# First attention layer of a two-layer gated block: transposes four steps behind the scores, maximum first in every step, slots of the 16 steps laid out anew

**Trace summary.** How to read it: one execution, slowest core, us unless ns; L and a number is a source line. 1 busy time by engine, 2 the same in 40 slices (tenths; PEclk the granted TensorE clock), 3 DMA queues, 4 the chain that set the end, 5 groups by cost and what they waited for, 6 DMA issues and landing times. The chain is left out here.

```text
span 4052.0 us, 88614 instructions
## 1 busy us (share of the span) xinstructions
PE 3547.0 (88%) x30931; PEld 3045.4 (75%) x30931; DVE 2509.2 (62%) x6703; ACT 2722.3 (67%) x6945; POOL 1581.5 (39%) x1904
## 2 busy tenths in 40 slices
PE   6888888888888857659999999999999986977989
PEld 5777777777777743448888888888888865976989
DVE  4656665666666548955555555565555546689766
ACT  5777777777777738636666666666666652487767
POOL 3666666666666632113333333333333330000000
PEclk8999999999999978979999999999999997999999
DMA  2000010001001012430000000001000004432333
GB/s 72 25 30 28 28 41 27 28 30 38 28 28 38 19 40 73 139 103 27 28 27 27 27 27 27 27 30 35 31 27 27 22 19 151 157 110 84 115 106 119
DMA packets 178714, 209.35 MB, mean 52 GB/s; under 512 B 13153, under 2 KB 151137, under 8 KB 178274
## 3 DMA queue, kind: packets, MB, share of 16 engines
q1 hardware_dynamic: 178274, 203.68, 15.7%
HBM read 133.37 MB, written 70.25 MB: 50 GB/s over the span
## 5 line engine op out<-in xcount | busy, mean ns | idle before, releaser
L1109 POOL TENSOR_TENSOR a_probs<-a_exps,a_inv_sums 128x512 f32<-128x512 f32 x512 | 535.4, 1046 | 802.9 <-DVE a_inv_sums L1082 798.4
L677 POOL TENSOR_TENSOR a_probs<-a_exps,a_inv_sums 128x512 f32<-128x512 f32 x512 | 532.3, 1040 | 437.3 <-DVE a_inv_sums L640 402.1
L987 ACT ACTIVATE a_exps<-a_ps_scores,a_minus_max 128x256 f32<-128x256 f32 x1024 | 480.2, 480 | 181.0 <-DVE a_minus_max L1065 181.0
L534 ACT ACTIVATE a_exps<-a_scores_masked,a_minus_max 128x256 f32<-128x256 f32 x1024 | 515.1, 508 | 114.6 <-DVE a_minus_max L621 113.3
L973 ACT COPY a_pT<-a_ps_pT 128x512 f32<-128x512 f32 x512 | 301.9, 590 | 293.0 <-PE a_ps_pT L928 288.5
L621 DVE CUSTOM_DVE_ANT_0 a_scores_masked<-a_ps_scores,a_minus_mask 128x256 f32<-128x256 f32 x1024 | 389.3, 417 | 104.6 <-PE a_ps_scores L409 74.0
L528 ACT COPY a_pT<-a_ps_pT 128x512 f32<-128x512 f32 x512 | 297.5, 581 | 185.3 <-PE a_ps_pT L444 185.0
L444 PE MATMUL a_ps_pT<-c_ident,a_probs 128*128 128x128 f32 x2048 | 332.9, 286 | 71.4 <-POOL a_probs L677 71.4
L928 PE MATMUL a_ps_pT<-c_ident,a_probs 128*128 128x128 f32 x2048 | 323.2, 280 | 33.9 <-ACT a_pT L973 33.8
L1065 DVE TENSOR_REDUCE a_minus_max<-a_ps_scores 128x2 f32<-128x512 f32 x512 | 344.2, 677 | 4.3 <-PE a_ps_scores L893 3.0
L444 PEld LDWEIGHTS a_ps_pT<-c_ident,a_probs 128*128 128x128 f32 x2048 | 226.1, 143 | 145.4 <-POOL a_probs L677 92.4
(11 more groups left out here) (347 smaller groups left out, 12353.8 us busy)
## 6 DMA issues: line engine op xcount, KB each, us to landing
a_ctx<-in_ctx SPq DMA_DIRECT2D x64, 256.0 KB, 3.3
x<-a_x_new SPq DMA_DIRECT2D x64, 256.0 KB, 2.1
xn<-a_xn_new SPq DMA_DIRECT2D x64, 256.0 KB, 2.1
f1u_xT_hi<-xT_dram SPq DMA_DIRECT2D x64, 256.0 KB, 2.7
f1u_xT_lo<-xT_dram SPq DMA_DIRECT2D x64, 256.0 KB, 3.0
a_x<-in_x SPq DMA_DIRECT2D x32, 256.0 KB, 3.7
a_x_res<-in_x SPq DMA_DIRECT2D x32, 256.0 KB, 3.0
f0u_xn<-xn SPq DMA_DIRECT2D x16, 512.0 KB, 3.9
```

The costliest lines, as they stand in the source:

```text
L534: nc.scalar.activation(exps[:, s % EB, qt, :], scores_masked[:, s % MB, qt, :], ACT.Exp, bias=minus_max[:, s % SB, qt:qt + 1], scale=-1.0, ...
L677: nc.gpsimd.tensor_tensor(probs[:, r % PB], exps[:, r % EB], inv_sums[:, r % SB, :].unsqueeze(2).broadcast_to([P, TT, S]), ALU.mult).then_ ...
L987: nc.scalar.activation(exps[:, s % EB, qt, :], ps_scores[s % SC][:, qt, :], ACT.Exp, bias=minus_max[:, s % SB, qt:qt + 1], scale=1.0, accu ...
L1109: nc.gpsimd.tensor_tensor(probs[:, r % PB], exps[:, r % EB], inv_sums[:, r % SB, :].unsqueeze(2).broadcast_to([P, TT, S]), ALU.mult).then_ ...
```

**Old kernel.**

| | before |
|---|---|
| median of 3 runs | 4058.07 us |
| the profiled execution | 4053.79 us |
| its span | 4052.0 us |
| TensorE busy (weight loads) | 3547.0 us, 88% (3045.4 us, 75%) |
| ScalarE busy | 2722.3 us, 67% |
| VectorE busy | 2509.2 us, 62% |
| GpSimd busy | 1581.5 us, 39% |

**Computes.**

```python
scale = jnp.sqrt(jnp.float32(DH))
qh = (q @ Wq).reshape(B, S, H, DH).transpose(0, 2, 1, 3)
kh = (k @ Wk).reshape(B, S, H, DH).transpose(0, 2, 1, 3)
vh = (v @ Wv).reshape(B, S, H, DH).transpose(0, 2, 1, 3)
score = jnp.einsum('bhqd,bhkd->bhqk', qh, kh) / scale + mask
attn = jax.nn.softmax(score, axis=-1)
z = jnp.einsum('bhqk,bhkd->bhqd', attn, vh)
z = z.transpose(0, 2, 1, 3).reshape(B, S, D)
z = z @ Wd
x = layernorm(z, g1, be1) + q
ff = jax.nn.relu(x @ W1 + b1) @ W2 + b2
return layernorm(ff + x, g2, be2)
...
x = x + jnp.tanh(g_xattn[0]) * _L0_xattn_ref(_layernorm(x, axis=-1), ctx_1024, ctx_1024, _lenS2, mask_1x1xSxS2_ff0, ...)
x = x + jnp.tanh(g_ffn[0]) * _L0_ffn_ref(_layernorm(x, axis=-1), ...)
x = x + jnp.tanh(g_xattn[1]) * _L1_xattn_ref(_layernorm(x, axis=-1), ctx_1024, ctx_1024, ...)
x = x + jnp.tanh(g_ffn[1]) * _L1_ffn_ref(_layernorm(x, axis=-1), ...)
```

**Patch.** Scores stay where they are. The transposes of a head come four steps behind its scores (LAG = 4) instead of three, and z follows one step later too. There are four buffers of exponentials instead of two, six of probabilities instead of four, and the transposed probabilities lie in a ring of 12 heads instead of two halves of 8. VectorE takes the maximum first in every step. The granules have new slots and banks; Y is cut into four granules instead of two. be1 is added to the normalized x ahead of time instead of to x5. The last layer norm and the store of a batch come one round later, so the loop has one more round at its end. Cut to its core:

```diff
-    EB, PB, SB, MB, ZB = 2, 4, 4, 4, 2
+    EB, PB, SB, MB, RING = 4, 6, 4, 4, 12
     SC = 2
-
-    granules = [(0, "H2", -2, 0), (1, "H3", -2, 1), (2, "CT", 1, 2), (3, "Y", -2, 0), (4, "XT", 1, 1), (5, "Y", -2, 0),
-                (6, "O", -1, 2), (8, "K", 1, 0), (9, "Q", 1, 1), (10, "V", 1, 2), (12, "X5", -1, 0), (14, "H0", -1, 1),
-                (15, "H1", -1, 2)]
-    LN_X, LN_O, LN_Y, LN_OUT = (12, 13, 13), (7, 8, 8), (6, 7, 7), (13, 14, 14)
-    MUL_G2, MUL_G1, ADD_BE1, ADD_XN, ADD_BE2, ADD_B2, MAXIMUM = 8, 9, 10, 11, 12, 15, 15
+    LAG = 4
+
+    granules = [(0, "H1", -2, 1), (1, "H2", -2, 0), (2, "H3", -2, 1), (3, "CT", 1, 2), (3, "Y", -2, 0), (4, "Y", -2, 0),
+                (5, "XT", 1, 1), (6, "Y", -2, 0), (7, "O", -1, 2), (8, "Y", -2, 0), (9, "Q", 1, 1), (11, "K", 1, 0),
+                (13, "X5", -1, 2), (14, "V", 1, 0), (15, "H0", -1, 1)]
+    LN_X, LN_O, LN_Y, LN_OUT = (11, 12, 13), (8, 9, 9), (9, 13, 15), (2, 3, 5)
+    MUL_G2, BE1_XN, MUL_G1, ADD_XN, ADD_BE2, ADD_B2, MAXIMUM = 0, 7, 10, 11, 1, 14, 6
...
-        pT = t.sb("pT", [P, ZB, TT, HPT, S])
+        pT = t.sb("pT", [P, RING, TT, S])
...
-                        c = slice(part * P, (part + 1) * P)
-                        for g in range(FT // 2):
+                        tt, pair = part // 2, part % 2
+                        c = slice(tt * P, (tt + 1) * P)
+                        for g in (2 * pair, 2 * pair + 1):
                             pe.wait_ge(done[f"H{g}"], at(1, 1))
-                            last = matmul_split(nc, out[:, part * D:(part + 1) * D],
+                            last = matmul_split(nc, out[:, tt * D:(tt + 1) * D],
                                                 [((hT[0][:, k, c], hT[1][:, k, c]), (w2[0][:, k, :], w2[1][:, k, :]))
                                                  for k in (2 * g, 2 * g + 1)], start=g == 0, stop=g == FT // 2 - 1)
...
                         if b.on(0) and s % 2 == 0:
                             pair_scores(b, s)
-                        exists, r = step(b, s - 5)
+                        exists, r = step(b, s - LAG - 2)
                         if exists and r % HPT == HPT - 1:
-                            z, off = r // HPT, -1 if s < 5 else 0
-                            pe.wait_ge(pT_done, b.at()(STEPS, s - 5 + 1))
+                            z, off = r // HPT, -1 if s < LAG + 2 else 0
+                            first = STEPS * b.n + s - LAG - 2 - (HPT - 1)
+                            pe.wait_ge(pT_done, b.at()(STEPS, s - LAG - 2 + 1))
...
-                                            pT[:, z % ZB, kt, half * ROWS + row, :], start=kt == 0 and half == 0,
+                                            pT[:, (first + half * ROWS + row) % RING, kt, :], start=kt == 0 and half == 0,
...
-                        exists, r = step(b, s - 3)
+                        exists, r = step(b, s - LAG)
                         if exists:
-                            pe.wait_ge(probs_done, b.at()(STEPS, s - 3 + 1))
-
-                            pe.wait_ge(pT_done, b.at()(STEPS, s - 4))
+                            held = (STEPS * b.n + s - LAG) % PB
+                            pe.wait_ge(probs_done, b.at()(STEPS, s - LAG + 1))
+
+                            pe.wait_ge(pT_done, b.at()(STEPS, s - LAG - 1))
                             for kt in range(TT):
                                 for qt in range(TT):
                                     last = nc.tensor.transpose(ps_pT[r % 2][:, kt, qt, :],
-                                                               probs[:, r % PB, qt, kt * P:(kt + 1) * P], ident[:])
+                                                               probs[:, held, qt, kt * P:(kt + 1) * P], ident[:])
...
+                            head = STEPS * b.n + s - LAG
+                            act.wait_ge(pT_full, b.at()(STEPS, s - LAG + 1))
+                            if head >= RING and (head - RING) % HPT == 0:
+                                act.wait_ge(z_full, (head - RING) // HPT + 2)
+                            nc.scalar.copy(pT[:, head % RING], ps_pT[r % 2][:].rearrange("p k q c -> p k (q c)")).then_inc(pT_done, 1)
...
-                        if s % 2:
-                            maximum(b, s)
+                        maximum(b, s)
                         for slot, m, off in outlets:
                             if slot == s and b.on(off) and m not in ("O", "Y"):
                                 outlet(b, m, off)
-                        if s % 2 == 0:
-                            maximum(b, s)
                         exists, r = step(b, s - 1)
...
-                            nc.gpsimd.tensor_tensor(probs[:, r % PB], exps[:, r % EB],
+                            nc.gpsimd.tensor_tensor(probs[:, (STEPS * b.n + s - 1) % PB], exps[:, r % EB],
...
+                        if s == BE1_XN and b.on(1):
+                            pool.wait_ge(full["XT"], b.at(1)(1, 1))
+                            held = xn[:, b.batch(1) % 3]
+                            nc.gpsimd.tensor_tensor(held, held, row("be1"), ALU.add).then_inc(xn_be1_done, 1)
...
-                        if s == ADD_BE1 and b.on(-1):
-                            pool.wait_ge(x5_step, b.at(-1)(2, 1))
-                            nc.gpsimd.tensor_tensor(x5[:], x5[:], row("be1"), ALU.add).then_inc(x5_step, 1)
                         if s == ADD_XN and b.on(-1):
-                            pool.wait_ge(x5_step, b.at(-1)(2, 2))
+                            pool.wait_ge(x5_step, b.at(-1)(1, 1))
+                            pool.wait_ge(xn_be1_done, b.at(-1)(1, 1))
                             nc.gpsimd.tensor_tensor(x5[:], x5[:], xn[:, b.batch(-1) % 3], ALU.add).then_inc(x5_done, 1)
...
-                run_unrolled(body, -2, 2)
+                run_unrolled(body, -2, 3)
```

More of the change, by code:

```diff
@@ L270, in masked_attention @@
          x_new_done, absmax_step, wait_carried, xn_new_normal, x5_normal, x5_step, x5_done, x5_b2_done,
-         y_normal, y_step, y_done, zeroed) = (t.loop_sem(x) for x in (
+         y_normal, y_step, y_done, zeroed, xn_be1_done) = (t.loop_sem(x) for x in (
              "xn_done", "scores_full", "max_done", "exp_done", "inv_done", "probs_done", "pT_full", "pT_done", "z_full",
              "z_hi_done", "z_done", "x_new_done", "absmax_step", "wait_carried", "xn_new_normal",
-             "x5_normal", "x5_step", "x5_done", "x5_b2_done", "y_normal", "y_step", "y_done", "zeroed"))
+             "x5_normal", "x5_step", "x5_done", "x5_b2_done", "y_normal", "y_step", "y_done", "zeroed", "xn_be1_done"))
         t.prime()
@@ L296, in body @@
                         sp.dma_start(x[:, b.par()], x_tiles[b.batch(2)]).then_inc(x_loaded[b.par()], 16)
[L297 to L305, removed]
-                run_unrolled(body, -2, 2)
+                    if b.on(-3):
+                        par = b.par(-3)
+                        sp.wait_ge(x_new_done, b.at(-3)(1, 1))
+                        sp.dma_start(x_out_tiles[b.batch(-3)], x_new[:, par]).then_inc(x_stored[par], 16)
+                        sp.wait_ge(xn_new_normal, b.at(-3)(TT, TT))
+                        sp.dma_start(xn_out_tiles[b.batch(-3)], xn_new[:, par]).then_inc(xn_stored[par], 16)
+                    if b.on(-1):
+                        sp.wait_ge(x_new_done, b.at(-3)(1, 1))
+                        sp.dma_start(x_res[:, b.par(-1)], x_tiles[b.batch(-1)]).then_inc(res_loaded[b.par(-1)], 16)
+                run_unrolled(body, -2, 3)
                 for par in range(2):
@@ L501, in background @@
                         normalize(b, 2, 0, xn[:, b.batch(2) % 3], x[:, b.par(2)], xn_done)
[L502 to L506, removed]
+                    if s == LN_OUT[2] and b.on(-3):
+                        par = b.par(-3)
+                        act.wait_ge(xn_stored[par], b.alternate(-3)(0))
+                        act.wait_ge(absmax_step, b.at(-5)(2, 1))
+                        normalize(b, -3, 3, xn_new[:, par], x_new[:, par], xn_new_normal)
                 def body(b):
@@ L512, in body @@
                                 outlet(b, m, off)
-                        exists, r = step(b, s - 6)
+                        exists, r = step(b, s - LAG - 3)
                         if exists and r % HPT == HPT - 1:
-                            z, off = r // HPT, -1 if s < 6 else 0
+                            z, off = r // HPT, -1 if s < LAG + 3 else 0
                             act.wait_ge(z_full, b.at(off)(ZT, z + 1))
@@ L593, in background @@
                         statistics(b, 2, 0, x[:, b.par(2)])
[L594 to L598, removed]
+                    if s == LN_OUT[0] and b.on(-3):
+                        par, at = b.par(-3), b.at(-3)
+                        dve.wait_ge(res_loaded[par], b.alternate(-3)(16))
+                        dve.wait_ge(x_stored[par], b.alternate(-3)(0))
                         dve.wait_ge(y_done, at(1, 1))
@@ L602, in background @@
                         dve.wait_ge(x_new_done, at(1, 1))
```

(30 more changed lines are left out.)

**After the run.** Faster: a run takes 1.8% less time than it did.

The changed kernel takes 3988.69 us (median of 4 runs, 3980.03 to 3991.76) against 4058.65 us (4 runs, 4056.99 to 4061.81): 70 us less, a ratio of 0.982 with a 95% interval of 0.9806 to 0.9833. The forecast was 3962 us.

A forecast was written before the change was run, and what follows sets the result against it. The prediction took the first attention layer to be bound by TensorE plus its waits. 3.1 us less waiting per batch, 99 us over 32, and 3 us more drain gave 4058 - 99 + 3 = 3962 us, 3915 to 4025 in 8 of 10 cases.

The forecast's parts named there:

- 99 - 0 - 3 = 96 us: Whole kernel: 99 us less waiting over 32 batches, no change in busy time, 3 us added for the drain.
- The sum of the waits: First attention layer, TensorE: all waits together become 2.4 us per batch instead of 5.5, 3.1 us less.
- The 5.5: TensorE's waits per batch before: 2.3 us for probabilities, 2.0 for the maximum, 1.2 for x5, read between 300 and 1447 us.
- waiting for probabilities: TensorE's transposes waiting for GpSimd's probabilities: 0.6 of 2.3 us per batch is left.
- 1.2 for the maximum: TensorE's scores waiting for VectorE's maximum: 1.2 of 2.0 us per batch is left, as score banks stay two.
- 0.1 for x5: TensorE's x5 transpose waiting for GpSimd: 0.1 of 1.2 us per batch is left, with one addition less ahead.
- H1 behind H0: TensorE, H1 following H0 in one bank, H0's outlet behind a maximum: a new wait of 0.5 us per batch.
- Busy time taken as constant: TensorE in the first attention: no matmul removed, so busy time was left at 38.5 us per batch.
- The start and the drain: End of the loop: a further round but nearly the same chain, 3 us added; nothing added for the start.
- the added step of distance: Transposes a step later behind six probability buffers give GpSimd one more step: their wait falls from 2.3 to 0.6 us per batch.
- the maximum ahead of the outlets: VectorE's maximum no longer queues behind ScalarE's high halves: the scores' wait falls from 2.0 to 1.2 us per batch.
- The way to slower: H1 behind H0 and VectorE's maximum-first queue hold TensorE up 1 us more per batch: 4090 us; slower has chance 0.05.

**Why the prediction was right in direction and range and 27 us too low.**

**The main cause.** The change makes the kernel 70 us faster because TensorE, which bounds the first attention and works in order, waits less. From the first exponential of the layer to the last, before, after, and after with the hidden product H0 moved out of the PSUM bank of H1:

```profile
41.40:1447.40 1406.00, 1244.25 (x12126) 1077.78 (x12123) 847.73 (x3555) 1071.50 (x3169) 913.81 (x1178) 0.98 0.09 29
45.80:1368.30 1322.50, 1257.59 (x12102) 1086.34 (x12103) 833.27 (x3552) 1077.18 (x3162) 907.98 (x1172) 0.98 0.10 31
45.40:1310.60 1265.20, 1236.33 (x12102) 1071.62 (x12103) 833.46 (x3552) 1070.28 (x3162) 907.46 (x1172) 0.99 0.10 32
```

TensorE's idle time fell from 161.8 (1406.0 less 1244.3) to 64.9 us over the 32 batches, 97 us. The waits for GpSimd's probabilities, for VectorE's maximum and for x5, which made 159.5 of the 161.8 us, shrank to 9.3 us. A good quarter of the gain was given back: TensorE's busy time rose by 13 us, and the start, the drain and the way to the second attention grew by 13.5 us. 97 - 13 - 13.5 = 70 us. The forecast had 99 - 0 - 3 = 96 us: its error is nearly all in the last two terms.

**The sum of the waits: right, its terms not.** The prediction took the waits from 5.5 to 2.4 us per batch, 3.1 less; measured over the 32 batches are 5.05 and 2.03 us, 3.0 less. That the difference came out is luck. The 5.5 was too high: the rows that it was read from ran to 1500 us, past the last exponential at 1447 us, and held one wait of 8.9 us for x5 that belongs to the drain.

```profile
1469.38 1.09 PE L330 MATMUL a_ps_misc<-c_ident,a_x 128*128 128x128 f32 x4 [8.85 <-POOL a_x L691]
```

In 300 to 1300 us x5 cost 18.7 / 22.8 = 0.8 us a batch and not 1.2. Then the prediction left 0.6 us of waiting for probabilities, 1.2 for the maximum and 0.1 for x5, and all three are practically gone there (0.5 us in 24 batches). It gave H1 behind H0 0.5 us, and that wait is 29.4 / 24 = 1.22 us. It overlooked the output product O of the attention, which waits 12.3 / 23 = 0.53 us for the low half of z. The errors offset each other.

**Busy time taken as constant: the step that failed.** "The change removes no matmul" is true, and the prediction let the busy time per batch stand, 38.5 us in its 200 us of the trace. In 300 to 1300 us it was 38.86 us before and is 39.47 us after. Part of it is TensorE's granted clock: 7 of 20 stretches of 50 us show 0.97 instead of 2 of 20. In slices of 1 us each of these is one fall of the clock, as here in the changed kernel:

```profile
404.00:405.00 1.00, 0.97 (x5) 0.97 (x6) 0.72 (x5) 0.72 (x4) 0.87 (x1) 0.61 0.00 0
405.00:406.00 1.00, 1.00 (x7) 1.00 (x7) 0.00 (x0) 0.00 (x0) 1.00 (x2) 0.50 0.00 0
406.00:407.00 1.00, 1.00 (x6) 1.00 (x6) 0.00 (x0) 0.00 (x0) 0.41 (x1) 0.50 0.00 0
407.00:408.00 1.00, 1.00 (x8) 1.00 (x7) 0.09 (x1) 0.63 (x2) 0.00 (x0) 0.68 0.00 0
```

What the four slices lack to 1.00 is 0.39 + 0.50 + 0.50 + 0.32 = 1.7 us, the same in each fall. Seven falls in 24.2 batches instead of two in 22.8 cost 0.34 us a batch by this estimate, a little over half of the 0.61 us. In the changed kernel all seven begin within about 0.7 us of the end of the new wait of H1. TensorE's timeline at one of them (start, duration, what; the wait before it in brackets):

```profile
487.11 0.66 PE L448 MATMUL a_ps_pT<-c_ident,a_probs 128*128 128x128 f32 x4
489.00 0.39 PE L346 MATMUL a_ps_misc<-a_ones,a_b_rows 128*128 128x256 f32 x1 [1.24 <-DVE a_hT_lo L570]
489.22 0.28 PE L72 MATMUL a_ps_misc<-a_x5T_hi,a_w_lo 128*128 128x256 f32 x1
489.34 0.28 PE L73 MATMUL a_ps_misc<-a_x5T_lo,a_w_hi 128*128 128x256 f32 x1
489.45 0.31 PE L74 MATMUL a_ps_misc<-a_x5T_hi,a_w_hi 128*128 128x256 f32 x1
489.57 0.41 PE L72 MATMUL a_ps_misc<-a_x5T_hi,a_w_lo 128*128 128x256 f32 x1
489.77 0.41 PE L73 MATMUL a_ps_misc<-a_x5T_lo,a_w_hi 128*128 128x256 f32 x1
489.99 0.41 PE L74 MATMUL a_ps_misc<-a_x5T_hi,a_w_hi 128*128 128x256 f32 x1
```

The matmuls start 0.12 us apart, and from 489.57 on 0.21 us apart. The granted clock of 50 us without such a fall, of 50 us with this one, and of 2 us inside it (TensorE busy, matmuls, clock, share and GB/s of the DMA):

```profile
500.00:550.00 50.00, 48.14 (x484) 1.00 0.09 28
...
450.00:500.00 50.00, 47.90 (x450) 0.97 0.10 33
```

```profile
490.00:492.00 2.00, 2.00 (x11) 0.50 0.00 0
```

0.50 is the level of 1.2 GHz and 1.00 that of 2.4 GHz. The Trainium skill, in "TensorE: Matmul & The Clock Gate" under "What's actually happening", says that in the kernels measured there the clock gate passed 4 or 8 of every 8 pulses and never a number between. This trace agrees, with 0.50 inside the fall, spacings of 0.21 and 0.12 us, and values such as 0.97 only as means over a stretch.

That the wait and the lost busy time belong together was shown by moving H0's product from the bank of H1 to a free one: nothing else changed, the kernel took 3922.5 us instead of 3988.7, TensorE's idle time fell by 1.11 us and its busy time by 0.68 us a batch. The clock accounts for about 0.46 of that 0.68 us by the same estimate (11.9 us of falls in 24.2 batches against 0.7 us in 25.3). Some 0.16 us more may be the way that busy time is counted: the last matmul ahead of a wait counts for 0.28 us, while otherwise the next one starts after 0.12. Together that is nearly all of it. So the shared bank alone cost the change 66 us, more than the 0.5 us x 32 = 16 us that the forecast gave it. The two profiled executions differ by 68 us: 57 us lie between the first exponential and the last, 5 us in the drain, and 6 us in the unchanged code at the end of the program.

**The start and the drain: undersized.** The prediction added 3 us, all for the drain. Measured were 4.4 us more to the first exponential (45.4 to 46.2 us in all kernels with the new slots, 41.4 to 42.2 us in those with the old, so it comes with the slots, whichever of them does it), 5.1 us more from the last exponential to the last x_new (the tail has H1 behind H0 too; with H0 in another bank the drain was 5.3 us shorter) and 4.0 us more from there to the second attention. The last of these also stands in the other kernels with the new slots (300.8 to 302.3 us, against 296.7 to 299.4 us with the old slots). The layer's own last step, the maximum over its output, follows the last x_new by 4.7 us after and 4.8 us before, so the 4.0 us lie in the code behind it, which did not change; the cause stays open.

**Which part of the change did it.** The prediction gave the larger share to the added step of distance (1.7 of 3.1 us a batch) and 0.8 us to the maximum ahead of the outlets. The runs weigh them otherwise. With the step of distance taken back alone, the kernel took 3999.1 us, 10 us more: it removes 1.38 us of waiting a batch, but 0.91 us comes back as busy time. Seven falls of the clock instead of one account for about 0.4 of that, and the rest isn't explained. The maximum first is the part that the others stand on: done alone in the old kernel it brought 26 us, and undone alone in the changed kernel it cost 133 us (4121.3 us), since VectorE then stood in front of outlets for up to 4.8 us, in the case looked at with finished scores behind it for the last 1.8 us, and TensorE's idle time rose by 3.3 us a batch. The buffers brought nothing in the old slots (4039.4 against 4035.9 us) and 26 us in the new ones (3999.1 against 4025.2 us). What the shorter x5 chain, the Y product in four granules and the new slots are worth one by one was not measured. The parts don't add up; each is worth what the others let it be.

**The way to slower**, H1 held up behind H0 by 1 us or more a batch, was a real effect (1.22 us) but stayed below what was gained.

**What to carry to other kernels.**

When the engine that sets the time works in order, put the instruction that others wait for ahead of those that wait themselves, before adding buffers or distance: here more buffers were worth 0 or 26 us, depending on the slots. In a rotation of PSUM banks check that no product follows its predecessor in the same bank by one short step, since both outlets (ScalarE's and VectorE's) must be through first; a change of one digit was worth 66 us. Price a short wait on TensorE above its length where the granted clock falls behind it (here 1.11 us of idle time less gave 1.8 us a batch), and count busy time per batch as well as idle time.

**What was not expected of the hardware.**

- Falls of TensorE's clock to 0.50 followed short idle times. In the kernel with the maximum in the old order all 20 stretches of 50 us held one or a part of one (21 falls); its timeline shows a wait of 1.23 us that ends at 710.80 us and a slower clock from about 712 us on, and a wait of 2.01 us that ends at 858.47 us and 0.72 at 858 to 860 us. With the waits of 1.2 us removed, TensorE was 98% busy and the clock fell once, at 1298 us, at a wait of 1.37 us. Not every such wait is followed by a fall (24 waits of H1, 7 falls; with the maximum first in the old kernel, 23 waits for x5 of 1.5 us and 4 falls), and one fall of the kernel before came behind waits of only 0.61 and 0.81 us; what decides it was not tested.
- The time of a kernel is not the sum of its waits at full clock: two versions with idle times of 3.24 and 1.86 us a batch differ by 10 us in total, where 44 us of idle time lie between them. The clock explains under half of the busy time that came back.
